# Expert choice and expert layers: the choice for two batches inside the second attention, and experts in 32 jobs of 128 rows

## What was changed

The choice is cut in two, each for a pair of batches. Normalising, turning and the gate's product of batches 0 to 2, and the whole choice of the first pair, are placed in the steps of the second attention; the last batch's and the second pair's choice lie inside the first expert jobs. An expert is now worked in two jobs of 128 rows: jobs 0 to 15 are the 16 experts for the first pair, jobs 16 to 31 the same experts in reverse order for the second. Eight experts' weights stay in SBUF, the other eight are read again. Gathers have ten places, results eight. Tiles of the phase are laid over those of earlier phases.

The core of the diff (the placement of tiles, the widening of the choice and the copies are left out):

```diff
 TPC = CHK // P
...
+    def turn_pair(self, pe, b, j, bank):
+
+        pe.wait_ge(self.xn_done, b * NT + 2 * j + 2)
+        for kd in range(KD):
+            for i in range(2):
+                mm = pe.transpose(bank[:, (2 * kd + i) * P:(2 * kd + i + 1) * P],
+                                  self.pr.xn_rows[:, 2 * j + i, bass.ts(kd, P)], self.pr.ident[:])
+        mm.then_inc(self.turned, 1)
...
+    def logits(self, pe, b, j, bank):
+
+
+        n = 4 * b + j
+        pe.wait_ge(self.xT_copied, n + 1)
+        if n == 0:
+            pe.wait_ge(self.pr.const_in, 48)
+        cols = slice(0, 2 * E1) if b % 2 else slice(E1, 3 * E1)
+        rows = slice(self.ROWS * (j // 2), self.ROWS * (j // 2 + 1))
+        for kd in range(KD):
+            mm = pe.matmul(bank[rows, (j % 2) * 2 * P:(j % 2 + 1) * 2 * P], self.pr.wg[:, kd, cols],
+                           self.pr.xT_pair[:, n % 2, bass.ts(kd, 2 * P)], start=(kd == 0), stop=(kd == KD - 1))
+        mm.then_inc(self.logits_done, 1)
...
+    def round(self, dve, q, r):
+
+        n, cols = self.ALL, bass.ts(r, 8)
+        left = self.pr.left[0:n, :]
+        now = left if r else self.pr.lg[0:n, q, :]
+        if r == 0:
+            dve.wait_ge(self.lg_taken, 4 * q + 4)
+            if q:
+                dve.wait_ge(self.wide_turned, q)
+        dve.max(self.pr.vals[0:n, cols], now).then_inc(self.vals_done, 1)
+        dve.wait_ge(self.vals_done, q * ROUNDS1 + r + 1)
+        if r == 0:
+            dve.tensor_scalar(self.pr.nmax[0:n, :], self.pr.vals[0:n, 0:1], -1.0, None, ALU.mult).then_inc(self.nmax_done, 1)
+        ins = dve.max_index(self.pr.idx[0:n, cols], self.pr.vals[0:n, cols], now)
+        if r < ROUNDS1 - 1:
+            ins = dve.match_replace(left, self.pr.vals[0:n, cols], now, LOWEST)
+        self.then(dve, ins)
...
+    def choosing(s):
+
+        b, t = divmod(s - NT * groups - NT, NT * groups)
+        return (b, t) if choice and 0 <= b < B - 1 else (None, None)
+
+
+    NORMALISED_AT = {1: (0, 1), 2: (2, 3), 3: (4,), 4: (5,), 5: (6,), 6: (7,)}
+    CHOICE_ROUNDS = (50, 51, 53, 54, 56, 57, 59, 60) if choice else ()
+    SUMS_AT, WIDEN_AT, WIDE_AT, CHOOSE_AT, EXP_AT, FETCH_AT = (52, 61, 63, 64, 65, 65) if choice else (-1,) * 6
...
                     misc(*uses[s][0]["prep"])
                 if s < UNITS:
                     scores(s)
                     if load and s == 0:
                         pe.wait_ge(proj_copied, 2 * (OWN + NEXT))
+                    if t in (4, NT):
+                        pe.wait_ge(choice.xT_copied, 4 * b + t // 2)
+                    if t in (6, NT + 2):
+                        pe.wait_ge(choice.lg_taken, 2 * b + t // 5)
                     if "setup" in uses[s][0]:
                         misc(*uses[s][0]["setup"])
                     if front and s - ROUTE_AT in (0, 1):
                         route(2 * (s - ROUTE_AT))
+                if t in (5, NT + 1):
+                    pe.wait_ge(choice.xT_copied, 4 * b + (2 if t == 5 else 4))
+                    for j in (0, 1) if t == 5 else (2, 3):
+                        choice.logits(pe, b, j, pr.bank[MISC[0]])
+                if t == 3:
+                    choice.turn_pair(pe, b, 0, pr.bank[MISC[1]])
+                    choice.turn_pair(pe, b, 1, pr.bank[MISC[0]])
+                if t == 5:
+                    choice.turn_pair(pe, b, 2, pr.bank[MISC[1]])
+                if t == NT - 1:
+                    pe.wait_ge(choice.lg_taken, 2 * b + 1)
+                    choice.turn_pair(pe, b, 3, pr.bank[MISC[0]])
                 if LAG_T <= s < UNITS + LAG_T:
                     probs_transpose(s - LAG_T)
                 if LAG_AV <= s < UNITS + LAG_AV:
                     attend(s - LAG_AV)
                 if front and s == ROUTE_AT:
...
+                    choice.take(dve, b, t // 9, pr.bank[MISC[0]])
+                if s in CHOICE_ROUNDS:
+                    choice.round(dve, 0, CHOICE_ROUNDS.index(s))
+                if s == WIDEN_AT:
...
+    def fetch(self, pool, k):
+        q, e = self.job(k)
+        if k % E1 == 0:
+            pool.wait_ge(self.choice.rows_made, 2 * q + 2)
+            pool.wait_ge(self.choice.xn_sent, 32 * (q + 1))
+        if k >= FETCHED1:
+            pool.wait_ge(self.in_T, k - FETCHED1 + 1)
+        pool.indirect_dma_start(self.pr.xg[:, k % FETCHED1, :], None, self.xn_dram[0:(q + 1) * B // 2 * S, :],
+                                bass.IndirectOffsetOnAxis(ap=self.pr.rows1[:, q, e:e + 1], axis=0)
+                                ).then_inc(self.xg_in[k % FETCHED1], 16)
+
+    def fetch_first(self, pool):
+        for k in range(self.EARLY):
+            self.fetch(pool, k)
+
...
+            sp.wait_ge(att["res_done"], 1)
+            for e in (0, 1):
+                load_weights(e)
+            for b in range(2):
+                write_batch(b)
+                send_batch(b)
+            sp.wait_ge(att["res_done"], att["units"] - NT)
+            for e in (2, 3, 4):
+                load_weights(e)
+            write_batch(2)
+            send_batch(2)
...
+            for e in reversed(range(E1 - SLOTS1)):
+                sp.wait_ge(ex.y_done, JOBS1 - (e + SLOTS1))
+                load_weights(e, again=True)
+            sp.wait_ge(pr.bias_in, 48)
...
+            def weigh(k):
+                q, e = ex.job(k)
+                dve.wait_ge(ex.y_done, k + 1)
+                if k >= OUT:
+                    dve.wait_ge(ex.added[(k - OUT) // E1], 16 * ((k - OUT) % E1 + 1))
+                dve.tensor_scalar(yo[:, k % OUT, :], y_bank[k % 2][:, 0:D], bias[:, 2, e:e + 1],
+                                  pr.gatew1[:, q, e:e + 1], ALU.add, ALU.mult).then_inc(ex.y_ready, 1)
+
+            choice.weigh(dve, 0, wide_bank)
+            for t in range(NT):
+                choice.normalise_dve(dve, LAST, t, att["rstd_done"])
+            dve.wait_ge(choice.weights_made, 2)
+            for k in range(JOBS1):
+                if k == 2:
+                    for half in range(2):
+                        choice.take(dve, LAST, half, logits_bank)
+                for r in ROUNDS_BEFORE.get(k, ()):
+                    choice.round(dve, 1, r)
+                if k == 8:
+                    choice.widen_rows(dve, 1)
+                if k == 9:
+                    choice.choose(dve, 1, wide_bank)
+                if k == 11:
+                    choice.weigh(dve, 1, wide_bank)
+                if k == E1:
+                    dve.wait_ge(choice.weights_made, 4)
+                weigh(k)
 
         @block.gpsimd
         def _(pool):
...
+            def add_out(k):
+                q, e = ex.job(k)
+                pool.wait_ge(ex.y_ready, k + 1)
+                if k % E1 == 0:
+                    pool.wait_ge(choice.x_written, 32 * (q + 1))
+                reach(pool, ex.added[q], 16 * (k % E1))
+                pool.indirect_dma_start(y_out.rearrange("b s d -> (b s) d"),
+                                        bass.IndirectOffsetOnAxis(ap=pr.rows1[:, q, e:e + 1], axis=0),
+                                        yo[:, k % OUT, :], None, compute_op=ALU.add).then_inc(ex.added[q], 16)
+
+            for k in range(ex.EARLY, FETCHED1):
+                ex.fetch(pool, k)
+            for k in range(JOBS1):
+                add_out(k)
+                if k + FETCHED1 < E1:
+                    ex.fetch(pool, k + FETCHED1)
+                if LATE_FETCHES <= k < LATE_FETCHES + E1 // 2:
+                    for n in range(2):
+                        ex.fetch(pool, E1 + 2 * (k - LATE_FETCHES) + n)
+            for q in range(2):
+                pool.wait_ge(ex.added[q], 16 * E1)
```

More of the change, by code:

```diff
@@ L71, in __init__ @@
         self.route_i = self.sb("route_i", [P, B, 8], U32)
-        self.ffn_bias = self.sb("ffn_bias", [P, B, D])
-        self.stage = self.sb("stage", [P, STAGE])
+        R = 2 * E1
+        with ExitStack() as over:
+            self.ffn_bias = self.sb("ffn_bias", [P, B, D], F32, over)
+        with ExitStack() as over:
+            self.wide, self.upper = self.sb("f1.wide", [P, 4, P], F32, over), self.sb("f1.upper_s", [P, 4, R], F32, over)
+            self.e_arg, self.e_val = (self.sb(f"f1.{nm}", [P, 3, R], F32, over) for nm in ("e_arg", "e_val"))
+            self.z_half = self.sb("f1.z_half", [P, 2, R], F32, over)
+            self.pick, self.diff, self.diff_picked = (self.sb(f"f1.{nm}", [P, R], F32, over) for nm in ("pick", "diff", "diff_picked"))
+        self.sb("ffn_bias_place", [P, B, D])
+        with ExitStack() as over:
+            self.stage = self.sb("stage", [P, STAGE], F32, over)
+        with ExitStack() as over:
+            self.xg = self.sb("f1.xg", [P, FETCHED1, D], F32, over)
+            self.acts = self.sb("f1.acts", [P, 3, 2, KD * P], F32, over)
+        self.sb("stage_place", [P, STAGE])
         self.w_hi, self.w_lo = [], []
@@ L95, in __init__ @@
         with ExitStack() as over:
[L96 to L101, removed]
+            self.sb("until_w1", [P, 2 * WC0 - 5 * WC1], F32, over)
```

(222 more changed lines are left out.)

358 lines of the change are left out of this document (175 added, 183 removed).

## The computation

```python
# x: 4 x 1024 x 256; x = x + attention(layernorm(x)), then x = x + ffn(layernorm(x))
def _L1_ffn_ref(x, Wg, bg, w1, b1, w2, b2, w3, b3):
    K = 64
    logits = jnp.einsum('bsd,de->bse', x, Wg) + bg          # 16 experts
    probs = jax.nn.softmax(logits, axis=-2)                 # over the 1024 tokens
    vals, idx = jax.lax.top_k(jnp.transpose(probs, (0, 2, 1)), K)
    tok = x[bidx, idx]
    h = jax.nn.relu(jnp.einsum('bekd,edo->beko', tok, w1) + b1b)   # 256 x 256 each
    h = jax.nn.relu(jnp.einsum('bekd,edo->beko', h, w2) + b2b)
    h = jnp.einsum('bekd,edo->beko', h, w3) + b3b
    out = h * vals[..., None]
    return jnp.zeros((B, S, O), x.dtype).at[bidx, idx].add(out)
```

## Where the time went without the edit

| | us |
|---|---|
| profiled execution, time | 1077.72 |
| its span | 1075.8 |
| TensorE busy in 860 to 880 (attention) | 20.00 of 20 |
| VectorE / ScalarE / GpSimd busy in 860 to 880 | 14.64 / 10.05 / 16.17 |
| TensorE / GpSimd busy in 940 to 960 (choice) | 2.96 / 5.98, granted clock 0.50 |
| TensorE / GpSimd busy in 1000 to 1020 (experts) | 19.02 / 16.34, granted clock 1.00 |
| indirect add to `out`, from issue to landing, least / median / most | 3.7 / 4.0 / 5.9 |
| GpSimd's own time for one indirect add / one indirect gather | 1.587 / 0.988 |

### One profiled run, no edit

One profiled execution on the slowest core, in us unless ns is written; L12 is line 12 of the kernel. 1 busy time (PEld: TensorE's weight loads), 2 busy tenths in 40 slices (PEclk: granted clock), 3 DMA queues, 4 the chain that ended last, 5 costly groups with the idle time before them and its releaser, 6 DMA issues.

```text
span 1075.8 us, 19076 instructions
## 1 busy us (share of the span) xinstructions
PE 989.1 (92%) x7012; PEld 885.7 (82%) x7012; DVE 687.0 (64%) x1506; ACT 484.6 (45%) x1041; POOL 523.9 (49%) x571
## 2 busy tenths in 40 slices
PE   8799999698999999999999799999999997649893
PEld 5699989587899999999998699999999996338773
DVE  3688878894767567576745677777777777441111
ACT  4666667442433333243322555655656543313320
POOL 1477858694110010011000467676676776445874
PEclk9999999999999999999999899999999999859997
DMA  9000002200221120202200000000000002926884
GB/s 308 2 2 2 2 2 79 80 1 1 79 80 42 39 79 0 78 1 78 83 5 1 1 2 1 2 2 1 1 2 2 1 1 69 343 75 158 213 196 44
DMA packets 49123, 57.88 MB, mean 54 GB/s; under 512 B 5000, under 2 KB 45328, under 8 KB 49040
## 3 DMA queue, kind: packets, MB, share of 16 engines
q1 hardware_dynamic: 42896, 48.38, 13.9%
q0 software_dynamic: 6144, 8.39, 4.5%
HBM read 44.18 MB, written 12.58 MB: 53 GB/s over the span
## 4 chain that ended last, share of the span: by engine, by line
PE 65%; POOL 6%; DVE 3%; DMA 3%; issue 2%; ACT 1%; DVEq 0%; SPq 0%; POOLq 0%
PE banks L1214 15%; PE banks L1197 15%; PE banks L708 10%; PE banks L686 10%; PE banks L1622 3%; PE banks L698 2%; DMA f1.xg<-xn_rows,f1.rows 2%; PE banks L521 2%; POOL f0.acc L1446 1%; PE banks L529 1%; POOL f0.scaled L1443 1%; PE banks L1634 1%; POOL out L1808 1%; PE banks L696 1%; PE banks L1643 1%
## 5 line engine op out<-in xcount | busy, mean ns | idle before, releaser
L1291 ACT ACTIVATE f0.hid<-banks,f0.b 128x512 f32<-128x512 f32 x128 | 87.9, 687 | 240.2 <-PE banks L1197 231.2
L1214 PE MATMUL banks<-f0.w_hi,f0.h_hi 128*128 128x256 f32 x512 | 146.7, 287 | 1.6 <-DVE f0.h_lo L1345 1.6
L1214 PE MATMUL banks<-f0.w_lo,f0.h_hi 128*128 128x256 f32 x512 | 144.0, 281 | 0.0
L1214 PE MATMUL banks<-f0.w_hi,f0.h_lo 128*128 128x256 f32 x512 | 143.8, 281 | 0.0
L995 POOL TENSOR_TENSOR a1.pT_lo<-a1.pT,a1.pT_hi 128x640 fp32r<-128x640 f32 x64 | 100.5, 1570 | 66.8 <-ACT a1.pT L785 66.8
L1343 DVE CAST f0.h_hi<-f0.hid 128x512 fp32r<-128x512 f32 x128 | 57.4, 449 | 118.3 <-ACT f0.hid L1291 117.8
L131 POOL TENSOR_TENSOR wait_carry<-one 128x1 f32<-128x1 f32 x35 | 7.8, 223 | 247.1 <-DVE f0.xn L1326 133.6
L686 PE MATMUL banks<-g_hi,xT_hi 128*128 128x308 f32 x384 | 124.3, 324 | 1.3 <-DVE xT_lo L851 1.3
L686 PE MATMUL banks<-g_hi,xT_lo 128*128 128x308 f32 x384 | 118.5, 309 | 0.0
L686 PE MATMUL banks<-g_lo,xT_hi 128*128 128x308 f32 x384 | 118.2, 308 | 0.0
L1214 PEld LDWEIGHTS banks<-f0.w_hi,f0.h_hi 128*128 128x128 f32 x512 | 96.5, 188 | 7.1 <-DVE f0.h_lo L1345 2.1
(11 more groups left out here) (227 smaller groups left out, 2664.7 us busy)
## 6 DMA issues: line engine op xcount, KB each, us to landing
stage<-f_w SPq DMA_DIRECT2D x16, 1024.0 KB, 6.9
f1.w<-f_w SPq DMA_DIRECT2D x48, 256.0 KB, 4.2
x_res<-x_in SPq DMA_DIRECT2D x4, 1024.0 KB, 12.1
xn_rows<-f1.xn SPq DMA_DIRECT2D x4, 1024.0 KB, 5.2
out<-x_res SPq DMA_DIRECT2D x4, 1024.0 KB, 10.5
stage<-a_wqT SPq DMA_DIRECT2D x1, 1024.0 KB, 6.0
stage<-a_wo SPq DMA_DIRECT2D x1, 1024.0 KB, 8.4
w_next<-a_wk SPq DMA_DIRECT2D x1, 768.0 KB, 6.7
```

The source lines that it names most:

```text
L1214: mm = pe.matmul(y_of(i, t), ht[:, i % RING, bass.ts(t, P)], w2_of(wt, j, f), start=(f == 0 and n == 0 and t % 2 == 0), stop=(f == FT - 1 ...
L1291: act.activation(hid[:, i % 2, :], h_bank[i % 2][:], ACT.Gelu, bias=b1[:, j, f:f + 1]).then_inc(gelu_done, 1)
```

## Expected

The prediction took the serial output adds to set the end: first add at 939, plus 142 us of chain, plus 9.6 us of tail, gives 1090.6 us of span; the time is 2 us more, 1092 us, range 1074 to 1112.

## Timing with the edit

The edit cost 3.7% of the run time.

The changed kernel takes 1120.0 us (median of four runs, 1115.56 to 1123.97) against 1080.34 us: ratio 1.0371, 95% interval 1.0341 to 1.0402. It is slower, by 8 us more than the top of the forecast range. The profiled execution spans 1116.2 us against 1075.8.

A forecast was written before the change was run, and what follows sets the result against it.

The forecast's parts named there:

- 142 us forecast: Experts' output adds, nearly all 32 serial: 30 cycles of 4.65 us, 140 us, plus 2 us at the change of pairs.
- the change of pairs: Output adds, where jobs 0 to 15 of one pair give way to 16 to 31 of the other: 2 us.
- 22 us forecast: Second attention's growth: about 16 us of TensorE work plus 6 us for rounds and waits; its end moves from 907.2 to near 929.
- 48 transposes and 48 passes, 16 us: TensorE in the attention: 48 transposes at 0.11 us and 48 gate passes over 256 columns at 0.216 us, about 16 us.
- six microseconds for the rounds and new waits: Attention: eight rounds of the choice, 2.2 us each on VectorE in steps filled to 73%, and new waits add 6 us.
- 10 us after the attention: First output add, after the last batch's normalising and six gathers: some 10 us after the attention, at 939.

## Looking back

### Why the direction was right and the size too small

**The main cause: 32 output adds in one chain.** The forecast said that with all jobs of one pair of batches in a row, nearly every indirect add must wait for its predecessor to land. That was right, and it is the main cause of the slowdown from 1080.3 to 1120.0 us. Before, the adds of two pairs alternated, and from the first add to the last 90.7 us passed; after it was 155.0 us, 64.3 more. Near the end an add starts every 4.5 us (1088.74, 1093.21) while GpSimd works 1.55 of them. Two runs settle it. With every second job's add sent to a spare tensor, so that an add waits only for the one two jobs back, the kernel took 1070.8 us instead of 1120.0. With that single chain put into the kernel before and nothing else changed, it took 1140.2 us instead of 1078.8. The gathers that GpSimd issues between adds are not what makes the cycle: over the last fifteen adds there are none, and it is 4.5 us there too.

The wait itself can't be dropped: two of these adds may hit one row. The Trainium skill says, in DMA: Bandwidth & Descriptors, section Rules for kernel authors, that an accumulating DMA reads its destination and writes it later with nothing held in between, so the earlier semaphore must be waited for; no run here tried it without the wait. The same page of the Trainium skill, section Anatomy of one DMA — SWDGE (gpsimd) path, fits a DMA by 2.0 us and its bytes over 436 GB/s; for the add's 128 KB that is an estimate of 2.3 us. The trace agrees: from the end of GpSimd's 1.55 us to the landing (3.72 from the start) pass 2.2 us. Beside bulk transfers it doesn't: for the first add, at 951.64 us, 5.0 us pass.

**What was mis-sized in the chain: 142 us forecast, 155 measured.** I took 30 cycles of 4.65 us, the shortest cycle of before, 4.55 us, plus 0.1, and 2 us at the change of pairs. The sixteen cycles from 1034 us on were 4.5, but the mean over all 31 was 5.0. Seven of them were 6.1 to 7.4 us, four among the first five and three from 1014 to 1034 us. The first four adds in GpSimd's timeline (other rows left out):

```profile
951.64 1.62 POOL L2000 DMA_INDIRECT out<-f1.yo,f1.rows  x1 [2.35 <-DVE f1.yo L1969]
959.01 1.59 POOL L2000 DMA_INDIRECT out<-f1.yo,f1.rows  x1 [4.44 <-DMA out<-f1.yo,f1.rows]
963.47 1.58 POOL L2000 DMA_INDIRECT out<-f1.yo,f1.rows  x1 [1.57 <-DMA out<-f1.yo,f1.rows]
969.60 1.59 POOL L2000 DMA_INDIRECT out<-f1.yo,f1.rows  x1 [3.24 <-DMA out<-f1.yo,f1.rows]
```

In all seven the add had its result in hand when the one before it landed, and started 0.8 us after that landing; what was longer was the flight, 5.3 to 6.6 us from start to landing against 3.8. The late three coincide with the second reading of weights; with it left out they shrank from 20.2 to 14.4 us and the kernel took 1112.7 us. In the early four VectorE's choice for the second pair has no part, since the results were ready 2 to 8 us before their adds. They lie where experts' weights and the last batch's stores are under way (DMA share 1.03 from 940 to 960 us, 0.99 from 960 to 980); which of these transfers makes them was not tried. The forecast treated loads beside the chain as nearly free, and over 4.65 us the seven cost 14 us. The change of pairs cost 2.5 more: the first add of the second pair waits for no landing, but GpSimd has two gathers to issue ahead of it, so it started 4.5 us after the last add of the first, not 2. The other cycles, a little under 4.65, gave 3 back: 13 us in all.

**Mis-sized too: the attention, 22 us forecast, 30 measured.** The step "48 transposes and 48 passes, 16 us" came to 6.7 us for each of the first two batches, so about 20 for three (the third can't be told from the rounds). The passes and transposes were there as counted, 48 each. In the first two batches' stretches TensorE's busy time grew by 11.9 us where the forecast's prices give 10.4 (eight passes took 1.84 us, so one 0.23 and not 0.216), and its idle time from 0.1 to 1.7, nearly all of it two waits of 0.8 us for a copy of the turned rows. In the third stretch TensorE was idle for 8.8 us of 87.8, against 2.0 of 70.4 before; 4.2 us of it are value products that waited for VectorE's residual add. The granted clock was 1.00 in this stretch before and 0.96 after (0.70 from 865 to 870, behind a gap of 2 us); what that cost was not taken apart.

The step "six microseconds for the rounds and new waits" was the poorer one. The last stretch grew by 17.5 us, 10.8 more than such a batch's 6.7, with VectorE busy for 19.51 of 20 us from 880 to 900. With rounds that cost VectorE about 1.5 instead of 2.2 us the attention was 7.4 us shorter and the kernel took 1113.4 us. So in these steps what VectorE saves, about 5.5 us over the eight rounds, is given back by the attention in full and somewhat more. VectorE had been at 73% of a step, 1.1 us of a step of 4 free, and the rounds are 2.2 us in one step; two steps in three got one.

**Also short: the first add.** I put it 10 us after the attention; it took 14.1. The first gather starts only at 935.15 us, right behind GpSimd's last product of the attention; the third, issued at 937.92 us, took 5.2 us to land beside the last batch's transfers (DMA share 0.95 from 937 to 952 us) and held TensorE until 943.1, where the first had taken 3.1. The granted clock was 0.50 from 940 to 945 us, the lower of TensorE's two levels (1.2 and 2.4 GHz), so that sixteen passes took 3.15 us and not the 1.80 of the next sixteen, and TensorE turns the last batch between the first jobs.

The errors add up: 8.5 for the attention's end (937.5 against 929), 4.1 for the first add, 13 for the chain, together 25.6 between the 1090.6 us of span forecast and the 1116.2 measured. All went the same way: each term was taken from a row with little beside it, and the new kernel puts more work beside every one.

**Where the hidden choice went.** The choice did leave the tail: from the attention's end to the first add it is 14.1 us, not 68.3. Of these 54 us the attention took 30 back, since the work was moved into steps without free time on TensorE and, in the rounds, on VectorE. Even with half the chain, the change gains only 8 us on the kernel before (1070.8 against 1078.8). The rest went in the experts: from the first add to the last that kernel took 105.6 us (948.9 to 1054.5) where before it was 90.7. From the first add until the last job's result was ready it was 92 us where before it was 84, with the last batch's and the second pair's choice between the jobs; from there to the last add 13.7 where before it was 6.5, since the adds had fallen behind while GpSimd issued two gathers after each. Jobs in turn for the one pair and the other, as before, inside the new kernel were not tried.

### What to carry to other kernels

When dependent read-modify-write DMAs are issued in turn for independent targets, the order of the jobs is what hides their flight; regrouping jobs by target makes a chain out of it. Where the chain sets the end, its length is the number of adds times the start-to-start time, here 31 times 5.0 us, with TensorE idle at its end. Before work is moved "beside" a stage, read each engine's free time in one step of that stage against the size of the piece put in it, not the mean share against the sum. And the bulk transfers beside this chain lengthened its links from 4.5 to as much as 7.4 us, so take a link from rows under the load that it will meet. Last, when a view names an engine's result as what released a wait, look up when that job's result was ready; here two such waits were for the landing of the add before.

### What the runs showed of the hardware that was not expected

- The rounds on 64 rows cost what those on 128 did: MAX8 over 512 columns took 0.68 us against 0.695, FIND_INDEX8 0.68 against 0.685. Choosing for half the batches at a time doubles that work: 16 rounds in place of 8.
- So did the gate's product: 8 passes of 256 columns took 1.84 us after (at 911.68), 8 of 512 columns 1.84 us before. Before, products into two different groups of output rows alternated; after, they follow each other in one group. That this is the reason was not tried.
- An indirect add's cycle hardly varies where few loads run beside it: 4.5 us in four kernels, in jobs of 128 and of 256 rows. Beside weight loads and stores its flight reached 6.6 us in the kernel after, against a median of 3.8.
- A TENSOR_SCALAR of VectorE on eight uint32 columns of 64 rows took 0.16 us with GpSimd free, and up to 1.53 us, until just after GpSimd's TENSOR_TENSOR had ended, where one was under way.
